# A decoder layer on one core: straight programs, running rings, a reordered second half, and key and value projections in 64-channel chunks

### Which function is being tuned?

```python
x = _layernorm(x + self_attention(x))          # 16 heads of 16, causal, plus a bias made of "lines"
x = _layernorm(x + cross_attention(x, ctx))    # 16 heads of 64, ctx is 256 tokens of 192 channels
x = _layernorm(x + experts(x))                 # 32 experts, 4 per token, and a shared one

# cross_attention, the part that the change touches most
q = query @ w_q                    # 256 -> 1024
kv = context @ w_kv                # 192 -> 2 x 1024
k, v = jnp.split(kv, 2, axis=-1)
attn = softmax(einsum('bhqd,bhkd->bhqk', q, k) * SCALE)
out = einsum('bhqk,bhkd->bhqd', attn, v) @ w_out + b_out
```

### What does the change do?

It has three parts. First, every engine but SyncE gets its passes and its expert rounds written out, with constants in the waits; the rings run on from pass to pass, and the pads, with a drain and a semaphore that waited for the queries, are gone. Second, the order in the pass changes. Third, the 192 context channels are taken as three chunks of 64 on both halves of the partitions: the lower half computes one output bank, the upper half another one, side by side. The output projection takes 256 columns at once instead of 128, into one bank of the o ring.

```diff
-CP = C // 2
+CC = C // XD
 # lead pass: ("keys", c) for c in range(4) -> range(2)
-    beside_next = {0: [("gl", 0), ("take_gl", 0)], 1: [("lines", 0)], 2: [("lines", 1)], 4: [("lines", 2)],
-                   5: [("norms", 0)], 9: [("proj", 0), ("take_proj", 0), ("wide1", 0)], 10: [("wide1", 1)],
-                   11: [("proj", 1), ("take_proj", 1), ("wide1", 2)], 12: [("wide1", 3)], 13: [("outer", 0)],
+    beside_next = {1: [("lines", 0)], 2: [("lines", 1)], 4: [("lines", 2)],
+                   5: [("norms", 0)], 9: [("proj", 0), ("take_proj", 0)], 10: [("wide1", 0)],
+                   11: [("proj", 1), ("take_proj", 1), ("wide1", 1)], 12: [("wide1", 2)], 13: [("wide1", 3), ("outer", 0)],
                    14: [("outer", 1)], 15: [("split", 1)], 16: [("rest1", 0), ("rest1", 1)],
                    17: [("moment", 0), ("take_moment", 0), ("wide2", 0)], 18: [("rest1", 2), ("rest1", 3), ("wide2", 1)],
-                   19: [("moment", 1), ("take_moment", 1), ("split", 0), ("wide2", 2)], 20: [("wide2", 3)]}
+                   19: [("wide2", 2)], 20: [("wide2", 3)]}
...
-                   12: [("norm2", 1)], 13: [("x2t", 0)], 14: [("shared", 0)], 15: [("gate", 0)], 16: [("choose", 0)],
+                   10: [("norm2", 1)], 13: [("x2t", 0)], 14: [("shared", 0)], 15: [("gate", 0)], 16: [("choose", 0)],
...
-    own = {16: [("keys", 0), ("keys", 1)], 17: [("sums", 0)], 18: [("keys", 2)], 19: [("turn_out", 0), ("keys", 3)]}
+    own = {16: [("keys", 0)], 17: [("sums", 0)], 18: [("keys", 1)], 19: [("turn_out", 0)]}
     if cross_part:
-        steps.append(("vals", 2))
         for n in range(CROSS_SLOTS):
             steps.append(("cross", n))
-            if n == 0:
-                steps.append(("vals", 3))
+            if n < 2:
+                steps.append((("vals", 1), ("take_vals", 0))[n])
             steps.append(("attend", n))
...
     steps += [("turn_heads", w) for w in range(4)]
+    if next_part:
+        steps += [("gl", 0), ("take_gl", 0)]
...
-    tail = [("vproj", 0), ("outputs", 0), ("take_v", 0), ("out", 0), ("vals", 0), ("norm1", 0), ("vals", 1), ("place", 0),
-            ("queries", 0), ("rest2", 0), ...
+    tail = [("vproj", 0), ("outputs", 0), ("take_v", 0), ("out", 0), ("vals", 0), ("norm1", 0), ("place", 0),
+            ("queries", 0), ("moment", 1), ("take_moment", 1), ("split", 0), ("queries", 1), ("rest2", 0), ...
...
-    with eng.Fori(1, B - 1) as i:
-        yield Pass(eng, "mid", BEFORE["mid"], COUNTS["mid"], i, i, i - 1, i + 1)
+    for i in range(1, B - 1):
+        yield Pass("mid", [a + (i - 1) * b for a, b in zip(BEFORE["mid"], COUNTS["mid"])], i, i - 1, i + 1)
...
                 def keys(n):
-                    o = a_free("k", n)
+                    o = a_free("k", 2 * n), a_free("k", 2 * n + 1)
                     for c in range(2):
-                        for k in range(2):
-                            mm = pe.matmul(o[:, c * T:(c + 1) * T],
-                                           wkv_s[:, k, (2 * n + c) * P:(2 * n + c + 1) * P], ct[:, k, :],
-                                           start=(k == 0), stop=(k == 1))
+                        cols = slice((2 * n + c) * P, (2 * n + c + 1) * P)
+                        for k in range(CC):
+                            for f in range(2):
+                                r = slice(f * XD, (f + 1) * XD)
+                                mm = pe.matmul(o[f][:, c * T:(c + 1) * T], wkv_s[r, k, cols], ct[r, k, :],
+                                               start=(k == 0), stop=(k == CC - 1))
...
                 def vals(n):
-                    o = a_free("v", n)
-                    for k in range(2):
-                        mm = pe.matmul(o[:, :], ct[:, k, n // 2 * P:(n // 2 + 1) * P], wkv_s[:, k, cols],
-                                       start=(k == 0), stop=(k == 1))
+                    free, ready_sem = (d_free, d_ready) if n else (a_free, a_ready)
+                    o = free("v", 2 * n), free("v", 2 * n + 1)
+                    for k in range(CC):
+                        for f in range(2):
+                            r = slice(f * XD, (f + 1) * XD)
+                            mm = pe.matmul(o[f][:, :], ct[r, k, n * P:(n + 1) * P], wkv_s[r, k, 512:1024],
+                                           start=(k == 0), stop=(k == CC - 1))
...
                 def scores2(p):
-                        pe.wait_ge(queries_ready, u.x + 1)
+                        pe.wait_ge(a_done, u.a + RA)
...
                 def out2(q):
-                    o, j, cols = d_free("out2", q), q // 2, slice(q % 2 * P, q % 2 * P + P)
-                    for k in range(8):
-                        mm = pe.matmul(o[:, 0:P], o2t[:, k, j * P:(j + 1) * P], wo_s[:, k, cols],
+                    o, j = o_bank("out2"), q // 2
+                    for k in range(q % 2 * 4, q % 2 * 4 + 4):
+                        mm = pe.matmul(o[:, j * D:(j + 1) * D], o2t[:, k, j * P:(j + 1) * P], wo_s[:, k, :],
                                        start=(k == 0), stop=(k == 7))
...
             experts(0)
-            with dve.Fori(1, E // NE) as i:
+            for i in range(1, E // NE):
                 experts(i)
```

More of the change, by code:

```diff
@@ L160, in plan @@
         elif name == "keys":
-            a.append(("k", n))
+            a += [("k", 2 * n), ("k", 2 * n + 1)]
         elif name == "vals":
-            a.append(("v", n))
+            (d if n else a).extend([("v", 2 * n), ("v", 2 * n + 1)])
         elif name == "queries":
[L165 to L168, removed]
+            if n:
+                a += [("q", c) for c in range(4)]
+            else:
+                d.append(("x1t",))
+        elif name == "out2" and n == 0:
+            o.append(("out2",))
         elif name == "x2t":
@@ L178, in plan, with __init__ @@
             d.append(("pos",))
-    d += [("pad", n) for n in range(-len(d) % RD)]
-    a += [("pad", n) for n in range(-len(a) % RA)]
-    assert len(o) % RO == 0
     return [{u: n for n, u in enumerate(r)} for r in (d, a, o)]
 class Pass:
-    def __init__(self, eng, kind, before, each, i, s, x, n):
+    def __init__(self, kind, before, s, x, n):
         self.steps = schedule(kind)
         (self.dn, self.an, self.on), self.s, self.x, self.n = plan(self.steps), s, x, n
[L192 to L196, removed]
+        self.d, self.a, self.o = before
+        self.s16 = None if s is None else s * 16
+        self.x16 = None if x is None else x * 16
+        self.x4 = None if x is None else x * GROUPS
     def d_bank(self, *u):
-        return self.dn[u] % RD
+        return (self.d + self.dn[u]) % RD
     def a_bank(self, *u):
-        return RD + self.an[u] % RA
+        return RD + (self.a + self.an[u]) % RA
     def o_bank(self, *u):
-        return RD + RA + self.on[u] % RO
+        return RD + RA + (self.o + self.on[u]) % RO
 COUNTS = {k: [len(r) for r in plan(schedule(k))] for k in KINDS}
@@ L211, with passes @@
 BEFORE["last"] = [a + b for a, b in zip(BEFORE["end"], COUNTS["end"])]
-def passes(eng):
-    yield Pass(eng, "lead", BEFORE["lead"], None, None, None, None, 0)
-    yield Pass(eng, "first", BEFORE["first"], None, None, 0, None, 1)
-    with eng.Fori(1, B - 1) as i:
-        yield Pass(eng, "mid", BEFORE["mid"], COUNTS["mid"], i, i, i - 1, i + 1)
-    yield Pass(eng, "end", BEFORE["end"], None, None, B - 1, B - 2, None)
-    yield Pass(eng, "last", BEFORE["last"], None, None, None, B - 1, None)
+def passes():
+    yield Pass("lead", BEFORE["lead"], None, None, 0)
+    yield Pass("first", BEFORE["first"], 0, None, 1)
+    for i in range(1, B - 1):
+        yield Pass("mid", [a + (i - 1) * b for a, b in zip(BEFORE["mid"], COUNTS["mid"])], i, i - 1, i + 1)
+    yield Pass("end", BEFORE["end"], B - 1, B - 2, None)
+    yield Pass("last", BEFORE["last"], None, B - 1, None)
 def totals():
@@ L449, in _ @@
             sp.dma_start(xp[:, :, 1:T + 1], xT[0, :, :].rearrange("(k p) t -> p k t", p=P)).then_inc(xt_loaded, 16)
+            for f in range(2):
+                half = slice(f * XD, (f + 1) * XD)
+                for g in range(2):
+                    sp.dma_start(wkv_s[half, :, g * 256:(g + 1) * 256],
+                                 wkv[:, (2 * g + f) * 256:(2 * g + f + 1) * 256].rearrange("(k p) n -> p k n", p=XD)
+                                 ).then_inc(loaded2, 16)
+                sp.dma_start(wkv_s[half, :, 512:1024],
+                             wkv[:, XH * XD + f * 512:XH * XD + (f + 1) * 512].rearrange("(k p) n -> p k n", p=XD)
+                             ).then_inc(loaded2, 16)
             for dst, src in (
-                (wkv_s[:, :, :], wkv.rearrange("(k p) n -> p k n", p=CP)),
                 (wout_s[:, :, :], wout.rearrange("(k p) n -> p k n", p=P)),
@@ L480, in load_context @@
                 sp.wait_ge(ctx_used, b)
-                sp.dma_start(ct[:, :, :], ctxT[at, :, :].rearrange("o (k p) t -> p (o k) t", p=CP)
-                             ).then_inc(ctx_loaded, 16)
```

(50 more changed lines are left out.)

66 lines of the change are left out of this document (33 added, 33 removed).

### What did one profiled run look like?

One profiled execution on the slowest core, in us unless ns is written; L12 is line 12 of the kernel. 1 busy time (PEld: TensorE's weight loads), 2 busy tenths in 40 slices (PEclk: granted clock), 3 DMA queues, 4 the chain that ended last, 5 costly groups with the idle time before them and its releaser, 6 DMA issues.

```text
span 1154.6 us, 20814 instructions
## 1 busy us (share of the span) xinstructions
PE 966.5 (84%) x6483; PEld 689.6 (60%) x6483; DVE 701.9 (61%) x2173; ACT 528.5 (46%) x1608; POOL 351.1 (30%) x361
## 2 busy tenths in 40 slices
PE   3788898989898989999989899999999994799800
PEld 2545675757575757575657575756676563678700
DVE  5457576667666767675667666766665484233257
ACT  1355466455635563566346635564566251123200
POOL 1432003250425042504150325042500412477711
PEclk9779999999999999998999999999999996899955
DMA  8930000010001000100010001000100103689463
GB/s 269 410 157 11 16 1 2 19 44 0 0 18 44 0 0 18 44 0 0 18 44 0 0 18 44 0 0 9 44 2 1 37 12 126 181 278 296 143 255 132
DMA packets 48657, 77.90 MB, mean 67 GB/s; under 512 B 7488, under 2 KB 37504, under 8 KB 48400
## 3 DMA queue, kind: packets, MB, share of 16 engines
q1 hardware_dynamic: 38096, 51.98, 13.9%
q0 software_dynamic: 8192, 16.82, 4.1%
q10 hardware_dynamic: 2304, 8.39, 2.0%
HBM read 41.48 MB, written 35.72 MB: 67 GB/s over the span
## 4 chain that ended last, share of the span: by engine, by line
PE 56%; DVE 14%; issue 12%; POOL 7%; DMA 3%; ACT 3%; PEld 2%; PEldq 1%; DVEq 0%; POOLq 0%; ACTq 0%; SPq 0%
PE bank L722 6%; PE bank L680 5%; PE bank L766 5%; PE bank L777 4%; PE bank L651 4%; POOL by_token L1160 4%; PE bank L636 4%; PE bank L737 4%; PE bank L567 2%; PE bank L598 2%; PEld bank L708 2%; PE bank L619 2%; PE bank L628 2%; PE bank L708 2%; PE bank L804 2%
## 5 line engine op out<-in xcount | busy, mean ns | idle before, releaser
L1105 POOL TENSOR_TENSOR rn<-ss,powers 128x64 f32<-128x64 f32 x8 | 84.6, 10575 | 283.4 <-DVE ss L1291 283.4
L973 ACT ACTIVATE prpt<-bank,nm 128x256 f32<-128x256 f32 x256 | 117.9, 473 | 86.7 <-DVE nm L1384 86.7
L1329 DVE CUSTOM_DVE_ANT_0 abnl<-abnl,bank,nsgn 128x128 f32<-128x128 f32 (+1 forms) x256 | 95.3, 410 | 75.8 <-issue 56.8
L1384 DVE TENSOR_REDUCE nm<-bank 128x2 f32<-128x512 f32 x128 | 82.2, 684 | 70.6 <-PE bank L722 54.8
L964 ACT ACTIVATE prpt<-abnl,nm 128x128 f32<-128x128 f32 (+1 forms) x256 | 113.5, 447 | 3.2 <-DVE nm L1329 2.8
L992 ACT ACTIVATE abnl<-bank 128x384 f32<-128x384 f32 x128 | 62.3, 487 | 65.8 <-PE bank L628 64.9
L722 PE MATMUL bank<-kt,abnl 64*128 64x256 f32 x512 | 75.1, 413 | 15.2 <-ACT prpt L973 15.1
L1545 DVE COPY prpt<-bank 128x512 f32<-128x512 f32 x128 | 81.8, 679 | 0.0
L636 PE MATMUL bank<-cst,prpt 128*128 128x128 f32 x384 | 71.5, 297 | 10.7 <-ACT prpt L989 6.3
L722 PEld LDWEIGHTS bank<-kt,abnl 64*128 64x128 f32 x512 | 45.8, 192 | 49.0 <-ACT prpt L973 38.3
L737 PE MATMUL bank<-cst,prpt 128*128 128x128 f32 x512 | 73.8, 286 | 1.4 <-ACT prpt L973 1.2
(11 more groups left out here) (216 smaller groups left out, 2066.2 us busy)
## 6 DMA issues: line engine op xcount, KB each, us to landing
slots<-zero SPq DMA_DIRECT2D x16, 512.0 KB, 5.7
by_token<-zero SPq DMA_DIRECT2D x16, 512.0 KB, 5.7
prpt<-wgu SPq DMA_DIRECT2D x32, 256.0 KB, 3.4
qks<-wdn SPq DMA_DIRECT2D x32, 128.0 KB, 3.6
abnl<-slots SPq DMA_DIRECT2D x16, 256.0 KB, 4.0
wall_s<-slots SPq DMA_DIRECT2D x16, 256.0 KB, 4.3
prpt<-by_token ACTq DMA_DIRECT2D x8, 512.0 KB, 5.0
xp<-xT SPq DMA_DIRECT2D x8, 256.0 KB, 2.9
```

Of the source, the lines that this page charges most:

```text
L973: ins = nc.scalar.activation(pr[:, h % RING, j * T:(j + 1) * T], o[:, j * T:(j + 1) * T], ACT.Exp, bias=nm2[:, h % RING, j:j + 1], scale=1 ...
L1105: pool.tensor_tensor(rn[:, :], ss[:, :], powers[:, :], ALU.pow).then_inc(lines_done, 1)
L1329: ins = nc.vector.tensor_tensor_reduce(out=nl[:, h % RING, cols], in0=ab[:, h % RING, cols], in1=o[:, cols], scale=nsgn[:, HEAD[h]:HEAD[h] ...
```

### How long did it take before?

| | before |
|---|---|
| median of 3 runs | 1157.28 us (1156.88 to 1161.6) |
| profiled execution | 1156.46 us, span 1154.6 us |
| TensorE matmuls busy | 966.5 us (84%), 6483 instructions |
| TensorE weight loads busy | 689.6 us (60%) |
| VectorE busy | 701.9 us (61%) |
| ScalarE busy | 528.5 us (46%) |
| GpSimd busy | 351.1 us (30%) |
| chain that ended last | TensorE 56%, VectorE 14%, issue 12%, GpSimd 7% |
| instruction queues | 22 + 43 packets, 0.71 MB |
| mean granted TensorE clock | 0.936 |

### What was predicted before the run?

TensorE was taken to set the pace (84% busy), so its time and waits count. Net 6.3 us a pass, 38 for six mid passes, plus 5 and 2, sum to 45 us: 1112 us predicted, range 1096 to 1134 us.

### Did it help?

New time over old: 0.9477, so faster.

The changed kernel takes 1098.26 us (median of 4 runs, 1093.47 to 1100.32) against 1157.38 us (now the median of 4 runs). Its time is 0.9477 of that of before, with a 95% interval of 0.9445 to 0.9509, so it is faster by some 59 us. The profiled execution took 1097.82 us, with a span of 1095.7 us.

The account below looks back on a forecast made before the run.

Parts of the forecast that it names:

- the seam: Loop's turn between mid passes: VectorE's 3.26 us in issue holds back the exponentials; about 3 us less per pass.
- the waits: TensorE's waits before self attention (0.87 us), second norm (1.36 us) and queries (0.86 us) mostly filled or removed: 2.5 us a pass.
- the first and the end pass: First and end passes, with one of the two parts each, give some 5 us.
- the experts' part: The three expert loop turns give 2 us.
- The other half of this term: At the seam, values are computed under the first scores' chain instead of ahead of it; no size of its own.
- Projections: Keys and values, 14.4 us a pass, become 13.5 us in pairs on row halves; saves 0.9 to 2 us, 1.5 taken.
- waiting for ScalarE at the keys: Counted against the gain: a key step needs both ScalarE banks, handed over late; 0.5 to 0.8 us of waiting per pass.
- The strongest counter-case: Written-out programs fetched every pass starve engines; two 3.26 us stalls a pass, eight passes lose 52 us, about 1164 us.

### Why was the prediction right, and where its steps missed?

The prediction said 1112 us, in 1096 to 1134 us, by a sum of 45 us. The time was 1098.26 us and the gain 59 us: the direction and the range held, the sum was a quarter too small, and its terms were less good than the sum: that their errors partly cancelled, the seam too large and the waits too small, is luck. For a mid pass it had 6.3 us, and 8.3 us were measured. For all else it had 7 us, and 9 us were measured: 4.7 us against 5 in the first and the end pass, 1.0 us against 2 in the experts' part, and 3.4 us ahead of the first pass, for which it had no term. The terms below are those of a mid pass, and "before" is the kernel before the change.

**The main cause is the order of the steps, and in it one move.** The wide copies, in which ScalarE writes the next sequence's queries and keys as bf16 after VectorE has taken their projection out of PSUM, went one slot later in ScalarE's program. With this alone put back the changed kernel took 1132.12 us instead of 1098.26 us. From the first projection of the next sequence to the keys of the cross attention, a mid pass took 20.3 us before and takes 16.8 us now: 3.5 of the 8.3 us. The stretch took 16.8 us in each of four kernels with the copies late, and 20.3 to 21.8 us in each of four with the copies early, whatever else was changed. With the whole order put back it took 1121.16 us, and the order alone, made in the kernel before, took 1133.4 us (26 us less). By comparison, undoing the 64-channel chunks gave 1114.1 us (16 us), and writing out the programs alone took 12 us off the kernel before (1145.97 us). The copies moved alone in the kernel before were not run.

**Waits, 2.5 us a pass forecast.** This step failed, in cause and size. The prediction took the three waits of TensorE that it saw beside moved steps: 0.87 us ahead of the self attention, 1.36 us ahead of the turned x2, 0.86 us ahead of the queries. All three vanished. But the wide copies, also moved, had no long wait of TensorE beside them and were given nothing. Their cost was spread over slots 9 to 14. With the copies put back, ScalarE was idle for some 2.5 us behind VectorE, VectorE then for 2.7 us behind ScalarE, and TensorE waited 0.5 to 0.8 us at five places; in the kernel before it waited 0.4 to 0.6 us at three, beside the 1.36 us. The earlier norm, which was credited with most of its 1.36 us, had little of its own: with the norm still early and the copies put back, the same turning of x2 waited 0.80 us for VectorE's logits, and the step after it 0.80 us again. Undoing the whole order cost 23 us, 3.3 us for each of seven passes.

**Clock.** The prediction had no term for it. In the profiled executions, the six mid passes took 115.2 us on average before, at granted clocks from 0.96 to 1.00 (means of a pass), and 106.9 us after, at 0.98 to 1.00. A pass of the changed kernel at the full clock takes 106.3 us, so the clock costs it 0.6 us a pass. The one pass before at the full clock took 113.7 us, so there it cost 1.5 us by the time, or 2.0 us by the busy time of the matmuls (103.7 us against 105.7 us). Some 0.9 to 1.4 us of the 8.3 us are thus clock, given back where TensorE waits less. They are part of what the other terms measured and do not come on top. The Trainium skill, page "TensorE: Matmul & The Clock Gate", section "HAM oscillation — how this bites in real kernels", describes a kernel whose clock falls back to half time and again because TensorE waits for DMA between its groups of matmuls. The traces here agree that the clock falls after waits, with 0.51 granted right after a wait of 2.55 us, though the waits here are short and for VectorE and ScalarE.

**Seam, 3 us a pass forecast.** The seam is where one mid pass gives way to the next. The prediction held VectorE's idle time at the loop's turn responsible for the late exponentials of the first scores, and this mechanism was right; the size was not. Written out, VectorE starts on the row maxima as soon as the scores are there, and the second scores follow the first after 4.0 us instead of 5.1 us; with the wait ahead of the values (0.74 us before, 0.23 us written out), that is some 1.6 us a seam. Writing out everything alone took 12.3 us off the kernel before. The other half of this term, the values computed under the scores' chain instead of ahead of it, gave nothing that shows, within some 4 us over the run: the kernel before with straight programs and the new order had a ratio to before of 0.9625 (0.9599 to 0.9651), and adding the new place of the values, the rings without pads and the wide output projection left it at 0.9623 (0.9603 to 0.9644). VectorE now copies those values ahead of the first turned probabilities, and TensorE waits 1.45 us for it. The prediction had no such wait. The Trainium skill, page "Advanced Engine Details and Errata", section "Control Flow Timing", puts a compare-and-branch at about 108 ns. At the loop's turn VectorE showed 3.26 us of idle time, 1.3 us of it after the scores had ended, so here the measurement decides what a turn can cost.

**A new wait that was not seen.** The second moment, a piece of the next sequence's preparation that was put between the turned x1 and the queries, fills TensorE's gap there. But its VectorE part goes ahead of the routing and of the shared expert's arithmetic. The chain of waits of the changed kernel in that stretch (start, us, what; a number after x counts instructions):

```profile
430.31 2.64 DVE qks L1189 x4
...
435.93 1.76 DVE o L1461
437.71 0.43 DVE sgh L1189
...
438.19 1.13 PE bank L834 x4
```

TensorE waits 2.55 us there, for VectorE's part of the shared expert. The wait stands in every kernel with the new order, also in the one with the wide copies put back (2.55 us), and not in the one with the whole order undone, where 0.78 us ahead of the queries is left. So it comes with one of the other moves of the order, and it fits that undoing everything cost less (23 us) than putting back the wide copies alone (34 us). That it is the moment's move which makes it was read from this chain, and not run by itself.

**Projections, 1.5 us a pass forecast.** The keys and values are computed in pairs, each on one half of the rows. The pairs ran better than the price taken for them, and more of the work saved was lost to waits. The prediction took 141 ns an instruction from eight scores in 1.13 us, start-up included; 24 key instructions took 2.79 us to the next instruction's start, 116 ns each. TensorE spends 94.8 us on keys and values, against 120.5 us with the chunks undone: 3.2 us a pass. But at the full clock a mid pass with the chunks undone took 108.1 us against 106.3 us, so only 1.8 us of it was time: 0.68 us went into a new wait for the norm, and 0.80 us into one after the keys. The prediction had 0.5 to 0.8 us of waiting for ScalarE at the keys. That this fits the 0.80 us in size is luck: the wait is for VectorE, and it is not there in the kernel with chunks and the old order. With the chunks undone the kernel lost 15.8 us in all. The Trainium skill, page "TensorE: Matmul & The Clock Gate", section "Part 3: Packing small matmuls — row/col tiling", says that matmuls placed in different tiles of the array run concurrently. This trace agrees: one key instruction takes 401 ns, and one starts every 116 ns in pairs on row halves, against every 222 ns one after the other.

**The strongest counter-case, starving for instructions.** The prediction gave this as the way to 1164 us: programs that have to be fetched for every pass, with two stalls of 3.26 us left in each. It did not come. The straight programs fetched 0.45 MB more, and written out alone the kernel before became faster, 1145.97 us.

The profile also shows how "issue" can mislead. VectorE's step on the self attention's logits, and the memset just ahead of it, before:

```profile
L1329 DVE CUSTOM_DVE_ANT_0 abnl<-abnl,bank,nsgn 128x128 f32<-128x128 f32 (+1 forms) x256 | 95.3, 410 | 75.8 <-issue 56.8 <-PE bank L636 9.5 <-PE bank L621 8.5
...
L1326 DVE MEMSET scratch<- 128x1 f32 x128 | 7.6, 59 | 27.1 <-ACT abnl L992 24.4 <-PE bank L777 1.5 <-PE bank L636 1.2
```

The same memset in the kernel before with its programs written out, then in the changed kernel:

```profile
L1326 DVE MEMSET scratch<- 128x1 f32 x128 | 7.6, 59 | 105.0 <-ACT abnl L992 103.4 <-PE bank L636 1.3
...
L1337 DVE MEMSET scratch<- 128x1 f32 x128 | 7.6, 59 | 54.8 <-ACT abnl L1009 52.8 <-PE bank L817 1.3
```

Idle time ahead of the two together was 102.9 us before and 105.5 us written out, so the 56.8 us of "issue" must have been nearly all the wait for ScalarE's absolute value under another name. It is the order that shortens this wait: 53.6 us with the order alone, 56.3 us in the changed kernel, and 96.5 us with the wide copies put back.

### What carries over to other kernels?

An engine that works in order makes a wait of its own into a wait for everybody behind it: place a copy one slot after the step that feeds it, and look for idle time of two engines that take turns, even where the bottleneck engine shows only short waits of 0.5 to 0.8 us. When work is taken from the bottleneck engine, look which neighbour's chain it was covering: here 3.2 us of matmuls per pass became 1.8 us of time. Removed waits pay twice where the clock falls after waits.

### What did the runs show of the hardware?

In these traces short waits were enough to halve the clock for some microseconds. Windows of 3 us of the changed kernel across the new wait of VectorE in one pass, with the busy time of each engine and the granted clock (PEclk):

```profile
core 0: us, PE busy (x) PEld busy (x) DVE busy (x) ACT busy (x) POOL busy (x), PEclk, DMA share, GB/s
...
328.80:331.80 3.00, 1.44 (x6) 1.00 (x8) 1.69 (x3) 0.00 (x0) 2.39 (x3) 0.92 0.25 87
331.80:334.80 3.00, 3.00 (x12) 1.88 (x12) 2.19 (x7) 0.42 (x2) 2.08 (x4) 0.51 0.25 87
```

And of the kernel with the wide copies put back, in slots 9 to 14 of one pass:

```profile
306.00:309.00 3.00, 2.20 (x15) 1.36 (x16) 2.25 (x11) 2.40 (x9) 0.00 (x0) 0.74 0.00 0
309.00:312.00 3.00, 3.00 (x13) 1.92 (x10) 2.46 (x7) 0.00 (x0) 0.85 (x2) 0.50 0.00 0
```

TensorE was busy for 1.44 us of 3 us in the one case and 2.20 us of 3 us in the other. Then it was busy throughout the next 3 us, at 0.51 and 0.50, which is the lower of its two clocks, 1.2 GHz of 2.4 GHz. The same wait does not always do it: the 2.55 us wait recurs from pass to pass, and the mean clock was below 1.00 in two of six mid passes, which took 108.0 and 108.2 us where the others took 106.2 to 106.3 us. What decides it is not shown.
